# Linear attention: low-rank products on 32 or 64 rows of the weights instead of 128

**Profiler page.** How to read it: one execution, slowest core, us unless ns; L and a number is a source line. 1 busy time by engine, 2 the same in 40 slices (tenths; PEclk the granted TensorE clock), 3 DMA queues, 4 the chain that set the end, 5 groups by cost and what they waited for, 6 DMA issues and landing times.

```text
span 3415.0 us, 99557 instructions
## 1 busy us (share of the span) xinstructions
PE 2945.7 (86%) x42698; PEld 1937.6 (57%) x42698; DVE 2522.9 (74%) x5230; ACT 1878.7 (55%) x3255; POOL 1100.1 (32%) x1294
## 2 busy tenths in 40 slices
PE   6999999998548888888669989998999999599994
PEld 4555555565235555555336556665556666388873
DVE  4677766675648888888668888888888885467774
ACT  3444444444347888888345556555556553166651
POOL 1232332221621222211233443334443332145552
PEclk6899998999779999999789999999999996599997
DMA  7376768200143344442200000000000000166666
GB/s 281 147 290 253 290 263 215 56 2 1 40 146 130 133 136 136 136 134 65 74 1 4 10 10 11 11 10 13 9 10 11 11 10 13 46 227 223 220 220 171
DMA packets 161609, 355.77 MB, mean 104 GB/s; under 512 B 13821, under 2 KB 98559, under 8 KB 154896
## 3 DMA queue, kind: packets, MB, share of 16 engines
q1 hardware_dynamic: 147088, 323.95, 27.7%
q0 software_dynamic: 14080, 25.45, 2.2%
HBM read 136.33 MB, written 216.67 MB: 103 GB/s over the span
## 4 chain that ended last, share of the span: by engine, by line
PE 48%; DVE 27%; ACT 15%; issue 6%; DMA 2%; SPq 1%; POOL 1%; DVEq 0%; POOLq 0%; ACTq 0%
PE ps L1558 5%; PE ps L135 5%; PE ps L137 4%; PE ps L136 4%; PE ps L346 2%; PE ps L905 2%; DVE t L494 2%; DVE t L2210 2%; ACT t L1044 2%; ACT t L1042 2%; PE ps L350 2%; PE ps L912 2%; PE ps L301 2%; PE ps L307 2%; PE ps L331 2%
## 5 line engine op out<-in xcount | busy, mean ns | idle before, releaser
L245 POOL TENSOR_SCALAR_AFFINE_SELECT t<-t 128x512 f32<-128x512 f32 x256 | 168.8, 660 | 591.8 <-ACT t L434 591.8
L1558 PE MATMUL ps<-t 128*128 128x512 f32 x608 | 322.9, 643 | 34.9 <-ACT t L1851 13.8
L434 ACT ACTIVATE t<-ps 128x768 f32<-128x768 f32 x256 | 207.1, 809 | 233.4 <-PE ps L333 233.4
L494 DVE TENSOR_REDUCE t<-ps 128x2 f32<-128x512 f32 (+1 forms) x512 | 260.7, 551 | 69.7 <-PE ps L307 69.5
L135 PE MATMUL ps<-t 128*128 128x512 f32 (+1 forms) x660 | 278.3, 422 | 35.6 <-DVE t L476 14.8
L1370 POOL DMA_INDIRECT deltas<-t x92 | 94.3, 1025 | 508.5 <-DVE t L1316 486.4
L137 PE MATMUL ps<-t 128*128 128x512 f32 (+1 forms) x660 | 257.6, 390 | 0.0
L136 PE MATMUL ps<-t 128*128 128x512 f32 (+1 forms) x660 | 256.8, 389 | 0.0
L2825 POOL DMA_INDIRECT answers<-t x156 | 153.9, 987 | 160.1 <-DVE t L2796 122.2
L482 DVE SCALAR_TENSOR_TENSOR t<-t,ps 128x512 fp32r<-128x512 f32 x128 | 95.6, 747 | 136.2 <-ACT t L412 70.8
L905 PE MATMUL ps<-t 128*128 128x512 f32 x230 | 129.6, 645 | 63.7 <-ACT t L1011 21.0
(11 more groups left out here) (443 smaller groups left out, 8300.0 us busy)
## 6 DMA issues: line engine op xcount, KB each, us to landing
paired<-t SPq DMA_DIRECT2D x14, 8384.0 KB, 38.4
t<-experts SPq DMA_DIRECT2D x39, 1536.0 KB, 6.8
sorted<-t SPq DMA_DIRECT2D x22, 1950.0 KB, 8.8
t<-in_wP SPq DMA_DIRECT2D x92, 320.5 KB, 3.5
experts<-t SPq DMA_DIRECT2D x8, 1536.0 KB, 5.6
t<-sorted SPq DMA_DIRECT2D x39, 260.0 KB, 5.9
t<-answers SPq DMA_DIRECT2D x16, 512.0 KB, 6.9
t<-in_wE SPq DMA_DIRECT2D x8, 768.0 KB, 38.2
```

The lines of the kernel that those rows point to most:

```text
L245: pool.e.affine_select(own, own, [[0, 2], [0, 2], [1, 128]], ALU.is_ge, 0.0, base=0, channel_multiplier=-1).then_inc(*kept(b, j))
L434: act.e.activation(pt[:, p, :, :], ps[:, k:k + 2, 0:384], ACT.Exp, scale=float(8 ** -0.5)).then_inc(*prob(b, j))
L494: m = dve.e.tensor_reduce(nmf[:, z, blk * 16 + 4 * g + i0:blk * 16 + 4 * g + i0 + 2], ps[:, k:k + 2, a0:a1], AX.X, ALU.max, negate=True)
L1558: pe.e.matmul(ps[out, k, :], lhs, rhs, start=True, stop=True).then_inc(*e_pe(u, name))
```

**Old kernel.**

- time, median of 3: 3400.72 us
- profiled execution: time, span: 3416.72 us, 3415.0 us
- TensorE, VectorE, ScalarE busy over the span: 86%, 74%, 55%
- stage C, 2000 to 2140 us: TensorE, VectorE, ScalarE busy: 126.62, 119.05, 84.16 us of 140
- granted TensorE clock in that stretch: 1.00

**Task.**

```python
D_MIX, D_DECAY, D_LORA, D_GATE = (32, 64, 16, 128)
mix_in = jnp.tanh((x + xx * time_maa_x) @ time_maa_w1)
mix = jnp.einsum('btfd,fdc->fbtc', mix_in.reshape(B_, T_, 4, D_MIX), time_maa_w2)
mrg, mwa, mk_, mv_ = (mix[0], mix[1], mix[2], mix[3])
...
w = -jax.nn.softplus(-(time_decay + jnp.tanh(xwa @ time_decay_w1) @ time_decay_w2)) - 0.5
k = xk @ w_key.T
kk = k + jnp.tanh(xk @ time_kkk_w1) @ time_kkk_w2
a = jax.nn.sigmoid(time_aaaaa + xwa @ time_aaa_w1 @ time_aaa_w2)
ma = jax.nn.sigmoid(time_misc_a + xwa @ ma_w1 @ ma_w2)
mk2 = jax.nn.sigmoid(time_misc_k + xk @ mk_w1 @ mk_w2)
```

**Change tried.** The nine low-rank products of a unit read only the rows that are not zero, of the weights and of the features alike. The four mixes use the four groups of 32 rows of P[3]. In step 13, kk uses rows 0 to 31, s0 rows 64 to 95, s1 rows 96 to 127, s2 rows 32 to 63. The decay (dw) uses rows 0 to 63. Order, banks, waits and the layout of the weights are unchanged.

```diff
             elif 5 <= s <= 8:
                 f = s - 5
                 pe.wait_ge(e_act, u, "mi")
-                one(u, f"m{f}", w["mw2"][:, f * 128:f * 128 + 128], P[3])
+                rank = slice(32 * f, 32 * f + 32)
+                one(u, f"m{f}", w["mw2"][rank, f * 128:f * 128 + 128], P[3][rank, :])
...
-                one(u, "kk", w["kw2"][:, 0:128], P[9])
-                one(u, "s0", w["waw2"][:, 128:256], P[8])
-                one(u, "s1", w["waw2"][:, 256:384], P[8])
-                one(u, "s2", w["kw2"][:, 128:256], P[9])
+                one(u, "kk", w["kw2"][0:32, 0:128], P[9][0:32, :])
+                one(u, "s0", w["waw2"][64:96, 128:256], P[8][64:96, :])
+                one(u, "s1", w["waw2"][96:128, 256:384], P[8][96:128, :])
+                one(u, "s2", w["kw2"][32:64, 128:256], P[9][32:64, :])
             elif s == 14:
-                one(u, "dw", w["waw2"][:, 0:128], P[8])
+                one(u, "dw", w["waw2"][0:64, 0:128], P[8][0:64, :])
```

**Predicted.** TensorE was taken to bound a stretch of each of the linear attention's 16 units. Savings of 1.1 us and 0.5 us per unit summed to 16 x 1.6 = 26 us, for a forecast of 3374 us, range 3345 to 3402.

**After the run.** Run time went up by 1.9%.

The changed kernel takes 3485.0 us (median of ten runs, 3455.22 to 3507.07) beside 3421.93 us for the kernel before in the same sessions: ratio 1.0188, 95% interval 1.0138 to 1.0238. The profiled execution after took 3516.99 us, more than the median, and 29.6 us of its surplus arose ahead of stage C, where nothing was changed; so the traces are compared over stage C alone, from the first to the last feature product. That stretch took 1105.0 us before (1694.8 to 2799.8) and takes 1177.9 us after (1724.4 to 2902.3): 72.9 us more.

The account below looks back on a forecast made before the run.

Parts of the forecast that it names:

- a product alone should cost what it did: Nine narrowed products per unit: instructions, columns and banks stay, only rows shrink to 32 or 64, so each alone costs the same.
- products on different row groups run side by side: In each linear attention unit, kk, s0, s1, s2 on four groups of 32 rows: about 1 us instead of 3.63.
- 1.1 us per unit from step 13: In kk, s0, s1, s2: three ScalarE gates arriving together take 2.07 us, ending near 2058.1 instead of 2059.19.
- 0.5 us per unit from overlap of the mix products and the decay with small neighbours: m products and dw, with other work between them, gain only by overlap with small neighbours; estimated at 0.5 us per unit.
- The rival: Groups sharing 128 columns don't overlap; tile switching adds 0.1 us for each of 144 products, 14 us: 3415 us; slower 0.09.

**Why the prediction was wrong.**

The prediction forecast 3374 us, 26.7 us under the 3400.72 us it started from, and gave 0.09 to slower by over 1%. Measured: 3485.0 us against 3421.93 us, ratio 1.0188.

**The main cause is TensorE's clock.** The four mix products (m0 to m3 in the diff), once on 32 rows, no longer hold the granted clock in their stretch of each unit (one of the 16 passes of the linear attention over 512 tokens): it falls from 1.00 to about 0.5 (2.4 to 1.2 GHz) and, in one unit, stayed there for some 14 us, until two products of 512 columns on all 128 rows had run. With the four mix products alone on 32 rows the kernel was slower by as much as with the whole change, ratio 1.0208 (1.0121 to 1.0295); with only these four put back on 128 rows the ratio was 1.002 (0.9977 to 1.0062). One more product on 128 rows before each mix product kept a unit at clock 1.00 and 75.26 us; the same product on 32 rows left it at 0.87 and 81.82 us, with the same columns. The linear attention grew from 1105.0 to 1177.9 us.

**The failed step: that "a product alone should cost what it did".** At equal clock it does within 0.1 us on either side: the narrow product took 1.12 us where the full one took 1.02 or 1.12 us. The step took the clock for given, as the profile before showed 1.00 in the stretch that was read (2000 to 2140 us; 0.98 over the whole linear attention), did not ask what held it there, and gave it no term in the sum. The mix products with mostly zero weights were part of what held it: at half the clock such a product took 2.07 us. The kernel before had a sign of this: seven times per unit it runs a product of constants on all 128 rows whose result it does not use, in a helper named `hold`; no run took these out. By the Trainium skill, page "TensorE: Matmul & The Clock Gate", section "What's actually happening", the clock is set by how busy TensorE has been of late. The trace differs from a reading of that as busy time alone: ahead of the fall TensorE was busy for 6.91 us of 8.00, as before the change (6.90 us), and for 26.53 us of 26.53 in the run with the extra products on 32 rows, at clock 0.52. The measurement decides.

**Right: products on different row groups run side by side.** The four products of step 13 (kk, s0, s1, s2) took 1.54 us on the timeline instead of 3.70 us; about 1 us had been forecast. The Trainium skill says so too, same page, section "Why this matters for your kernels": a product of 32 rows alone takes as long as one of 128, and four on distinct row groups overlap. Here the trace agrees, to within 0.1 us for the product alone (1.12 us, against 1.02 or 1.12 us on 128 rows) and with a factor of 2.4 for the four (3.70 / 1.54).

**Right in size, wrong in reason: 1.1 us per unit from step 13.** In a unit that kept its clock, with the mix products on 128 rows, 72.09 us were measured against 73.26 us, 1.17 us less. The prediction let ScalarE's three gates (the activations that read s0, s1 and s2) set the limit. They did run in one piece (1.84 us), but TensorE waited 0.96 us for VectorE's sum for kk, which frees the bank of its next group and stood behind other VectorE work.

**Wrong: 0.5 us per unit from overlap of the mix products and the decay with small neighbours.** The term came from no row. The decay still took 1.07 us on the chain of waits, and a mix product 1.05 us where it had taken 0.86 us; the 1.17 us above, with the decay narrow, are used up by the 1.13 us at step 13 (2.50 us instead of 3.63 us to the next group).

**The gain that was real was given back too.** With the mix products on 128 rows and the rest narrow, eight of twelve units lost some clock; in one of these it fell behind step 13 and the decay, and the unit took 74.92 us. The linear attention took 1105.8 us, as before (1105.0 us). Whether step 13 or the decay does it was not tried, nor what the chip itself counts.

**The rival was real, but small.** Extra cost in switching between tiles was named as the way to a slower kernel, at 0.1 us for each of 144 products, 14 us. At clock 1.00 the first mix product of a unit and the full product ahead of it each took 0.1 us longer from start to start than before the change (1.06 and 1.05 us instead of 0.95 and 0.96 us), and so around the third; the second and the decay show nothing. An estimate from the first and third is 6 us over the 16 units, against the 72.9 us that the linear attention lost.

**What to carry to other kernels.**

Products that multiply zeros may be holding TensorE's clock. Before narrowing them, look at what else runs on all 128 rows around them, and read the granted clock by stretches of a few microseconds before and after; a busy share that does not change is no assurance. Narrow those that then run side by side, and leave on 128 rows those that stand alone among small products, but here even that only broke even.

**What the runs showed of the hardware that was not expected.**

- With TensorE busy nearly throughout in both (15.47 of 15.52 us and 26.53 of 26.53 us), the granted clock depended on the rows of the products: 1.00 with four extra products per unit on 128 rows, 0.52 over the stretch with the same on 32 rows, in the longest unit (282 instructions in each).
- The weights that the full mix products multiply are zero in three quarters of the rows, and they held the clock all the same (1.00 over the unit before).
- Once the clock is low, the small products around take longer too and the stretch grows: in the kernel with the extra products on 32 rows it took 26.53 us against 15.52 us.
- Changes of shape cost about 0.1 us each at clock 1.00: from its start to the next start the first mix product took 0.95 us before and 1.06 us after, and the full product ahead of it 0.96 and 1.05 us.
